# Projection stage: scale and shift moved to ScalarE behind the transposes, the gate multiply moved to GpSimd

## The chip, the cores and the metric

The kernel runs as one program on one core of a Trainium2 chip. A core has TensorE (matmuls and transposes, PE in the profile), VectorE (DVE), ScalarE (ACT), GpSimd (POOL), a queue that issues transfers (SyncE, SP) and 16 DMA engines. The metric is the device time of one execution in microseconds; the time of a kernel is the median of its runs.

## The reference

Two transformer layers over 4096 tokens of 256 channels, in float32. Layer 0 is a linear attention and a mixture of 8 experts, of which each token takes 2; layer 1 is a softmax attention with 16 heads and rotary positions, and a product-key memory. Each half of a layer has a modulation: six vectors of 256 per batch element, computed from a condition.

```python
x = x + gb * _L0_ffn_ref(h, ...)                 # end of layer 0: gate times the experts' output
mod = (_silu(L1_c) @ L1_wmod).reshape(L1_c.shape[0], 6, 1, -1)
sa, ca, ga, sb, cb, gb = (mod[:, 0], mod[:, 1], ...)
h = _layernorm(x, axis=-1) * (1 + ca) + sa       # scale 1+ca and shift sa, one value per channel
qkv = (h @ Wqkv).reshape(b, l, 3, H, DH)         # and then q and k are rotated
```

The lines above are what the stage in question computes: the experts' outputs are weighted, summed, multiplied by the gate and added to the tokens; the tokens are normalised, scaled and shifted; and they are projected to q, k and v.

## The kernel before

The program runs stages one after the other: modulation, linear attention (two stages), routing, experts, `stage_project`, `stage_attention`, and the product-key memory. The change lies in `stage_project`, with small edits in `stage_modulation` and `stage_attention`.

`stage_project` works on NG = 8 groups of G = 4 tiles of 128 tokens. For one group g:

- GpSimd gathers the 8 blocks of expert outputs (`gather`, L1131) when VectorE has copied the addresses (`ask`, L1151). There are two buffers, so group g + 2 is asked for when group g has been mixed.
- ScalarE multiplies the first expert's rows by their weights (`mix_first`, L1259), VectorE adds the second's (`mix_second`, L1160) and multiplies the sum by the gate into `c_upd` (L1165).
- `residual` on VectorE adds `c_upd` to the tokens (L1171) and takes mean and variance (L1174, L1177). ScalarE takes the square root (`deviation`, L1269). VectorE inverts it (L1181), normalises (L1184, four instructions), multiplies by the scale (L1190) and adds the shift (L1194).
- TensorE transposes the result `c_h` (L1327, eight transposes), and ScalarE copies it out of PSUM to `c_hT` (L1273).
- For each of the four tiles s, TensorE projects to q and k (L1339, `project`) and to v (L1344). VectorE rotates q and k (`rotate`, L1201 to L1207: three products that read PSUM, and a sum). TensorE transposes the rotated tile (`turn_channels`, L1334). There is one PSUM bank for q and k, so the projection of tile s + 1 waits until tile s has been rotated: in this kernel for `rot_ready`, the end of the sum L1207.
- ScalarE writes the high part of the four blocks of transposed q and k (`high`, L1287), VectorE the remainders (`remainders`, L1221), and SyncE stores both. In groups 2 and 6 ScalarE also keeps two blocks (L1291), and in groups 3 and 7 there is a difference of them (L1216, L1295, L1225).

The order on every engine is written out by hand. VectorE runs, for group g, with group g + 1 prepared in between: rotate tile 0, mix_second(g + 1), rotate tile 1, residual(g + 1), rotate tile 2, normalise and shift (g + 1), rotate tile 3, remainders(g). ScalarE: v of tile 0, mix_first(g + 1), v of tiles 1 and 2, deviation(g + 1), v of tile 3, the copy of hT(g + 1), high(g). TensorE: project tiles 0 to 3 with the transposes of the tile before behind each, then the transposes of `c_h` for g + 1, then those of tile 3. The stage starts when four loads have landed (`w_in`): gates, modulation, Wqkv and the rotary table, issued by SyncE one after the other (L1111 to L1115).

In `stage_attention` VectorE sets `t_peak` to a low value (L1559), and GpSimd writes constants into `t_k` (L1537) and `t_v` (L1539).

Of the kernel before, what the change touches and what calls it, by code (L numbers as in the profile page):

```python
# [23 lines left out]
P = 128  # L24
# [76 lines left out]
def stage_modulation(k):  # L101
    nc, io = k.nc, k.io
    with ExitStack() as ctx:
# [16 lines left out]
        dve_steps, row_ready, row_out, bc_in = sem("m_dve"), sem("m_row"), sem("m_rowout"), sem("m_bc")  # L120
        with nc.Block() as block:
            @block.sync
            def _(sp):
# [3 lines left out]
                for l in range(2):  # L127
# [7 lines left out]
                             k.modrow_dram[0].rearrange("b m d -> (b m d)").partition_broadcast(P)).then_inc(bc_in, 16)  # L135
                sp.wait_ge(row_ready, 2)
                sp.dma_start(k.modrow_dram[1], row[:, 1, :, :]).then_inc(row_out, 16)
                sp.wait_ge(row_out, 32)
                sp.wait_ge(bc_in, 16)
# [930 lines left out]
def stage_project(k):  # L1070
    nc, io = k.nc, k.io
    with ExitStack() as ctx:
# [9 lines left out]
        std = sb("c_std", [P, G])  # L1082
        xn = sb("c_xn", [P, G, D])
        h = sb("c_h", [P, G, D])
# [14 lines left out]

        w_in, steps, sl_ready, mix_used = sem("c_w"), sem("c_steps"), sem("c_sl"), sem("c_mu")  # L1100
        y_in = [sem(f"c_yin{u}") for u in range(2)]
        stats_ready, std_ready, h_ready = sem("c_st"), sem("c_std"), sem("c_h")
# [5 lines left out]
        with nc.Block() as block:  # L1108
            @block.sync
            def _(sp):  # L1110
# [4 lines left out]
                sp.dma_start(rope[:].rearrange("p a t d -> p (a t) d"), io["rope"].rearrange("a (t p) d -> p (a t) d", p=P)).then_inc(w_in, 16)  # L1115
                sp.nop().then_inc(parts_out, 16 * 2 * DC)
# [13 lines left out]
            def _(pool):  # L1130
# [7 lines left out]

                gather(0, 0)
                gather(0, 1)  # L1140
                for i in range(0, NG // 2 - 1):
                    for u in range(2):
                        gather(i + 1, u)

            @block.vector
            def _(dve):
                o = Order(dve, steps)
                V = nc.vector
                mod = lambda g, t, m: t[:, bass.ds(g // GB, 1), m, :].to_broadcast([P, G, D])
# [5 lines left out]
                def mix_second(i, u, more):  # L1155

                    g = i * 2 + u
                    dve.wait_ge(first_ready, (g + 1) * G)
                    for s in range(G):
                        o.mark(V.scalar_tensor_tensor(mix[:, s, :], Y[:, u, s, 1, :], k.wts[:, 1, bass.ds(g * G + s, 1)],  # L1160
                                                      mix[:, s, :], ALU.mult, ALU.add))
                    o.settle()
                    if more:
                        ask(g + 2, u)
                    V.tensor_tensor(upd[:], mix[:], gb0[:, bass.ds(g // GB, 1), :].to_broadcast([P, G, D]), ALU.mult).then_inc(mix_used, 1)  # L1165
# [13 lines left out]
                def normalise(g):  # L1179
# [3 lines left out]
                    for s in range(G):  # L1183
                        o.mark(V.tensor_scalar(xn[:, s, :], k.x[:, bass.ds(g * G + s, 1), :], mv[:, s, 0:1], std[:, s:s + 1],  # L1184
                                               ALU.subtract, ALU.mult))

                def shift(g):

                    o.settle()
                    o.mark(V.tensor_tensor(xn[:], xn[:], mod(g, k.mods, CA), ALU.mult))  # L1190
                    o.settle()
# [37 lines left out]
                dve.wait_ge(w_in, 64)  # L1229
                FRONT = G + 1 + G + 1 + G + 1  # L1230
                TURN = FRONT + 3 * G
                mix_second(0, 0, True)
                residual(0)
                normalise(0)
                shift(0)

                def group(i, u, ahead, more):
# [10 lines left out]
                    if ahead:  # L1248
                        normalise(g + 1)
                        shift(g + 1)  # L1250
# [7 lines left out]
            def _(act):  # L1258
# [11 lines left out]

                def turned(g):
                    act.wait_ge(hT_done, g + 2)
# [996 lines left out]
```

## Time and profile before

| | us |
|---|---|
| median of 3 runs | 2759.06 |
| the runs | 2758.99, 2759.06, 2766.68 |
| the profiled execution | 2755.65 |
| its span on the core | 2753.9 |
| busy in the span: TensorE, VectorE, ScalarE, GpSimd | 2344.6, 1943.2, 1506.6, 469.0 |

In the tables of the profile a group of instructions has its line, engine and operation, what it writes and reads, how often it ran, its busy time in us, the mean duration of one in ns, and the idle time of the engine right before it with what ended that idle time. In a timeline the columns are the start in us, the duration in us (of a run of like instructions, where there are several), engine, line and operation; the number in brackets is the idle time of the engine ahead of it.

### The profile page before, as it was taken

The page shows a single profiled execution, that of the slowest core. Times are in us where ns is not written, and L with a number is a line of the kernel's source. Part 1 is how long each engine was busy: PE and PEld are TensorE (multiplying, and loading weights), DVE is VectorE, ACT ScalarE, POOL GpSimd, SP SyncE. Part 2 cuts the span into 40 slices and gives each one's busy share as a digit, 9 for nine tenths or more (in the row PEclk, how much of TensorE's full clock was granted, in tenths as well). Part 3 has the DMA queues.
Part 4 walks back from the last instruction along what each step waited for, and adds up shares of the span by engine and source line. Part 5 has one row for each costly group of instructions (what it writes and reads, how often), then busy time and mean ns, then how long its engine had stood idle before and what let it go on. Part 6 is the DMA issues. An engine that isn't in the chain of part 4 may idle for free. (4 is left out here: it accounts for less than half of the span.)

```text
span 2753.9 us, 35840 instructions
## 1 busy us (share of the span) xinstructions
PE 2344.6 (85%) x12378; PEld 1207.6 (44%) x12378; DVE 1943.2 (71%) x4510; ACT 1506.6 (55%) x1980; POOL 469.0 (17%) x468
## 2 busy tenths in 40 slices
PE   5968699999956646999999999999999999677886
PEld 2658566666633322333333333333333333245554
DVE  4647733333328857888888888888888887298996
ACT  1114211111112222888888888888888888555552
POOL 0013121111144210000000000000000000077775
PEclk8975579999979985999999999999999999899998
DMA  5136301111143344133233323323332330177776
GB/s 177 69 107 230 103 27 47 46 45 46 45 111 107 138 132 57 31 61 61 39 53 61 54 39 60 61 45 47 61 53 40 60 59 11 60 220 234 247 228 179
DMA packets 126140, 244.47 MB, mean 89 GB/s; under 512 B 28902, under 2 KB 69350, under 8 KB 119562
## 3 DMA queue, kind: packets, MB, share of 16 engines
q1 hardware_dynamic: 88682, 147.77, 23.4%
q0 software_dynamic: 27056, 85.09, 10.6%
q10 hardware_dynamic: 10224, 9.31, 1.0%
q8 instruction: 102, 1.67, 0.3%
q14 instruction: 76, 0.62, 0.1%
HBM read 187.67 MB, written 53.37 MB: 88 GB/s over the span
## 5 line engine op out<-in xcount | busy, mean ns | idle before, releaser
L1574 DVE TENSOR_REDUCE t_peak<-t_mx_ps 128x2 f32<-128x1024 f32 (+1 forms) x896 | 936.3, 1069 | 189.3 <-PE t_mx_ps L1671 178.5
L1634 ACT ACTIVATE t_p<-t_sT_ps 128x1024 f32<-128x1024 f32 x1024 | 991.6, 1022 | 127.2 <-PE t_sT_ps L1696 127.1
L1671 PE MATMUL t_mx_ps<-t_k,t_q 48*128 48x512 f32 x1792 | 504.0, 442 | 87.4 <-DVE t_peak L1574 87.4
L1707 PE MATMUL t_pv_ps<-t_p,t_v 128*32 128x512 f32 x4096 | 546.4, 605 | 0.7 <-ACT t_p L1634 0.6
L1696 PE MATMUL t_sT_ps<-t_q,t_k 50*128 50x512 f32 x2048 | 485.9, 440 | 13.3 <-DMA t_q<-t_negT 8.9
L1696 PEld LDWEIGHTS t_sT_ps<-t_q,t_k 50*128 50x128 f32 x2048 | 205.2, 185 | 350.3 <-ACT t_p L1634 281.3
L1671 PEld LDWEIGHTS t_mx_ps<-t_k,t_q 48*128 48x128 f32 x1792 | 221.0, 190 | 303.8 <-DVE t_peak L1574 233.9
L1871 POOL DMA_INDIRECT p_Y<-in_L_table_dram,p_sl x256 | 254.8, 995 | 224.8 <-DVE p_sl L1956 148.7
L1543 POOL COPY t_v<-v 128x256 f32<-128x256 f32 x32 | 12.7, 400 | 1211.5 <-PE t_pv_ps L1707 1211.5
L1038 DVE TENSOR_TENSOR e_fuse<-e_u_ps,e_silu 128x512 f32<-128x512 f32 x71 | 49.1, 691 | 204.2 <-PE e_u_ps L972 204.2
L1642 ACT ACTIVATE t_gain<-t_sT_ps 128x1024 f32<-128x1024 f32 x128 | 131.0, 1023 | 101.3 <-PE t_sT_ps L1671 101.3
L1570 DVE CUSTOM_DVE_ANT_0 t_sums<-t_mx_ps,t_gain 128x512 f32<-128x512 f32 x256 | 174.1, 680 | 0.0
L1707 PEld LDWEIGHTS t_pv_ps<-t_p,t_v 128*32 128x32 f32 x4096 | 80.8, 108 | 182.9 <-issue 181.3
L2136 PE MATMUL p_out_ps<-p_Y,p_diag 128*128 128x256 f32 x512 | 127.1, 405 | 31.9 <-ACT p_diag L2063 31.7
L1016 ACT COPY e_y<-e_y_ps 128x256 f32<-128x256 f32 x71 | 26.4, 372 | 202.4 <-PE e_y_ps L981 202.4
L972 PE MATMUL e_g_ps<-wg,e_xT 128*128 x284 | 136.1, 602 | 0.4 <-issue 0.3
L981 PE MATMUL e_y_ps<-wd,e_fuseT 128*128 x568 | 134.3, 379 | 0.9 <-DVE e_fuseT L1042 0.9
L972 PE MATMUL e_u_ps<-wu,e_xT 128*128 x284 | 134.3, 595 | 0.0
L2136 PEld LDWEIGHTS p_out_ps<-p_Y,p_diag 128*128 128x128 f32 x512 | 102.8, 204 | 65.6 <-ACT p_diag L2063 44.3
L941 POOL DMA_INDIRECT e_x<-h_dram,e_sl x73 | 68.8, 943 | 354.6 <-DVE e_sl L1046 351.7
L2126 PE MATMUL p_sim_ps<-wsim,p_hT 128*128 128x512 f32 x256 | 119.3, 611 | 11.4 <-ACT p_hT L2047 11.4
L981 PEld LDWEIGHTS e_y_ps<-wd,e_fuseT 128*128 128x128 f32 x568 | 107.9, 190 | 45.5 <-issue 34.6
(219 smaller groups left out, 2663.4 us busy)
## 6 DMA issues: line engine op xcount, KB each, us to landing
t_q<-qk_dram SPq DMA_DIRECT2D x192, 128.0 KB, 4.9
t_k<-qk_dram SPq DMA_DIRECT2D x192, 128.0 KB, 7.6
qk_dram<-c_parts SPq DMA_DIRECT2D x32, 512.0 KB, 3.7
ys_dram<-e_y ACTq DMA_DIRECT2D x71, 128.0 KB, 1.7
od_dram<-t_o SPq DMA_DIRECT2D x128, 64.0 KB
od<-od_dram SPq DMA_DIRECT2D x16, 512.0 KB, 5.8
t_kd<-kd_dram SPq DMA_DIRECT2D x192, 32.0 KB, 7.7
x_res<-in_L_attn_x_dram SPq DMA_DIRECT2D x1, 4096.0 KB, 21.1
```

The costliest lines, as they stand in the source:

```text
L972: mm = nc.tensor.matmul(ps[:], XT[:, w, c, :], weight[:, bass.ds(e, 1), c, :], start=(c == 0), stop=(c == DC - 1))
L981: mm = nc.tensor.matmul(y_ps[:, 0:D], fuseT[:, c, :], k.wd[:, bass.ds(e, 1), c, :], start=(c == 0), stop=(c == FC - 1))
L1570: nc.vector.tensor_tensor_reduce(sums[:], mx_ps[:, 2, :], gain[:, jm % 2, GAINING.index(tile), :], 1.0, LOWEST, ALU.add, ALU.max, peak[:, ...
L1574: nc.vector.reduce_max(peak[:, w, at:at + count], mx_ps[:, 0:2, :] if count == 2 else mx_ps[:, 2:3, :], AX.X).then_inc(mx_read, 1)
L1634: nc.scalar.activation(probs[:, kt % 2, hf * 1024:(hf + 1) * 1024].rearrange("p (j n) -> p j n", n=512), sT_ps[:, slot], ACT.Exp).then_inc ...
L1642: nc.scalar.activation(gain[:, jm % 2], sT_ps[:, slot], ACT.Relu).then_inc(e_done, 1)
L1671: return nc.tensor.matmul(to, q[half:half + ROWS, u, m * P:(m + 1) * P], keys[half:half + ROWS, u], start=True, stop=True)
L1696: mm = nc.tensor.matmul(sT_ps[:, slot, j, :], kk[half:half + ROWS + PARTS, u, kt * P:(kt + 1) * P], q[half:half + ROWS + PARTS, u, qb * 51 ...
L1707: mm = nc.tensor.matmul(pv_ps[j * VW:(j + 1) * VW, :], v[:, u, kt, :], probs[:, kt % 2, j * 512:(j + 1) * 512], start=(kt == 0), stop=(kt ...
L1871: nc.gpsimd.indirect_dma_start(Y[:, u, j, :], None, io["L1_table"], bass.IndirectOffsetOnAxis(ap=sl[:, u, j:j + 1], axis=0)).then_inc(y_in ...
L2126: mm = nc.tensor.matmul(sim_ps[:, u % 2, n * 512:(n + 1) * 512], hT[:, c, u * P:(u + 1) * P], k.wsim[:, c, n * 512:(n + 1) * 512], start=( ...
L2136: mm = nc.tensor.matmul(out_ps[:, 0:D], diag[:, v % 2, j, :], Y[:, v, j, D:], start=(j == 0), stop=(j == PH - 1))
```

## The change

The diff does five things.

- The normalisation goes from VectorE to ScalarE, as an ACTIVATE with a scale (1/std) and a bias (-mean/std) per token. VectorE computes that bias, one instruction on 128x4 (`inverse`).
- Scale and shift of the modulation are applied after the transposes, where a channel is a partition: the copy of hT out of PSUM becomes two ACTIVATEs of 128x512 with a scale and a bias per partition. Their values come by four loads of 256 single numbers each (`modT`), which the stage waits for at its start. `c_h`, and the two VectorE instructions on 128x1024 that made it, are gone.
- Gate times mix (`c_upd`) of groups 2 to 7 goes to GpSimd, ahead of the gather that it issues at that point. Groups 0 and 1 stay on VectorE.
- TensorE projects tile s + 1 when the three products have read tile s (`qk_read`), and no longer after the sum.
- Semaphores are merged: in the modulation stage, and in the attention stage, where the initial value of `t_peak` is now written by GpSimd, behind its six writes into `t_k`.

```diff
+                for a, m in enumerate((SA, CA)):
+                    for b in range(B):
+                        sp.dma_start(modT[:, a, b, :], k.modrow_dram[1][b, m, :].rearrange("(c p) -> p c", p=P), allow_slow_non_contiguous=True).then_inc(w_in, 16)
...
+                def update(g):
+                    pool.wait_ge(second_ready, (g + 1) * G)
+                    pool.wait_ge(stats_ready, g * G)
+                    nc.gpsimd.tensor_tensor(upd[:], mix[:], gb0[:, g // GB:g // GB + 1, :].to_broadcast([P, G, D]), ALU.mult).then_inc(mix_used, 1)
...
+                for g in range(NG):
+                    if g >= ON_VECTOR:
+                        update(g)
+                    if g + 2 < NG:
+                        gather((g + 2) // 2, g % 2)
...
-                def normalise(g):
+                def inverse(g):
                     dve.wait_ge(std_ready, g + 1)
                     o.mark(V.reciprocal(std[:], std[:]))
                     o.settle()
-                    for s in range(G):
-                        o.mark(V.tensor_scalar(xn[:, s, :], k.x[:, bass.ds(g * G + s, 1), :], mv[:, s, 0:1], std[:, s:s + 1],
-                                               ALU.subtract, ALU.mult))
-
-                def shift(g):
-
-                    o.settle()
-                    o.mark(V.tensor_tensor(xn[:], xn[:], mod(g, k.mods, CA), ALU.mult))
-                    o.settle()
-
-                    dve.wait_ge(hT_done, g + 1)
-                    V.tensor_tensor(h[:], xn[:], mod(g, k.mods, SA), ALU.add).then_inc(h_ready, 1)
+                    V.scalar_tensor_tensor(minus[:], mv[:, :, 0], -1.0, std[:], ALU.mult, ALU.mult).then_inc(minus_ready, 1)
...
-                    o.mark(V.tensor_tensor(t2[:, :, HALF:], qk[:, :, 0:HALF], tab(1, HALF, DH), ALU.mult))
+                    V.tensor_tensor(t2[:, :, HALF:], qk[:, :, 0:HALF], tab(1, HALF, DH), ALU.mult).then_inc(qk_read, 1)
                     o.settle()
+                    dve.wait_ge(qk_read, g * G + s + 1)
...
+                def normalise(g):
+                    act.wait_ge(minus_ready, g + 1)
+                    act.wait_ge(hT_done, g + 1)
+                    for s in range(G):
+                        nc.scalar.activation(xn[:, s, :], k.x[:, bass.ds(g * G + s, 1), :].rearrange("p o d -> p (o d)"), ACT.Identity,
+                                             bias=minus[:, s:s + 1], scale=std[:, s:s + 1]).then_inc(xn_ready, 1)
+
                 def turned(g):
                     act.wait_ge(hT_done, g + 2)
-                    nc.scalar.copy(hT[:], hT_ps[:]).then_inc(hT_ready, 1)
+                    for c in range(DC):
+                        nc.scalar.activation(hT[:, c, :], hT_ps[:, c, :], ACT.Identity, bias=modT[:, 0, g // GB, c:c + 1],
+                                             scale=modT[:, 1, g // GB, c:c + 1]).then_inc(hT_ready, 1)
...
                     if ahead:
                         deviation(g + 1)
+                        normalise(g + 1)
                     values(g, 3)
...
-                    pe.wait_ge(h_ready, g + 1)
+                    pe.wait_ge(xn_ready, (g + 1) * G)
...
-                        pe.wait_ge(rot_ready, g * G + s)
+                        pe.wait_ge(qk_read, g * G + s)
                         project(g, s)
                         turn_channels(g, s - 1)
```

## Rows read from the trace of the kernel before

**Rows 1.** The page: VectorE in 40 slices of the span.

```profile
DVE  4647733333328857888888888888888887298996
```

**Rows 2.** Stretches, groups 2 and 6: length, busy by engine, granted clock, DMA.

```profile
876.54:899.27 22.73, 14.15 (x56) 8.51 (x56) 20.45 (x43) 7.41 (x18) 9.50 (x8) 1.00 0.43 148
...
969.82:992.89 23.07, 15.85 (x56) 9.24 (x56) 20.47 (x43) 7.05 (x16) 0.00 (x0) 0.93 0.26 101
```

**Rows 3.** Timeline of VectorE through group 2.

```profile
880.43 1.22 DVE L1165 TENSOR_TENSOR c_upd<-c_mix,c_gb 128x1024 f32<-128x1024 f32 x1
881.56 0.68 DVE L1201 TENSOR_TENSOR c_t<-c_qk_ps,c_rope 128x512 f32<-128x512 f32 x1
...
882.94 0.69 DVE L1207 TENSOR_TENSOR c_rot<-c_t 128x512 f32<-128x512 f32 x1
...
886.66 0.66 DVE L1201 TENSOR_TENSOR c_t<-c_qk_ps,c_rope 128x512 f32<-128x512 f32 x1
...
888.74 0.18 DVE L1181 RECIPROCAL c_std<-c_std 128x4 f32<-128x4 f32 x1
...
892.78 0.68 DVE L1201 TENSOR_TENSOR c_t<-c_qk_ps,c_rope 128x512 f32<-128x512 f32 x1
...
896.33 2.04 DVE L1221 SCALAR_TENSOR_TENSOR c_parts<-c_T_ps,c_parts 128x512 fp32r<-128x512 f32 x3 [1.48 <-ACT c_parts L1287]
```

**Rows 4.** Timeline of TensorE around the transposes of group 3.

```profile
888.76 1.98 PE L1339 MATMUL c_qk_ps<-c_wqkv,c_hT 128*128 128x512 f32 x4 [1.79 <-DVE c_rot L1207]
...
891.45 0.60 PE L1334 MATMUL c_T_ps<-ident,c_rot 128*128 128x128 f32 x4
892.91 1.09 PE L1327 MATMUL c_hT_ps<-ident,c_h 128*128 128x128 f32 x8 [0.87 <-DVE c_h L1194]
```

**Rows 5.** Timeline of ScalarE at the same place.

```profile
894.04 1.01 ACT L1273 COPY c_hT<-c_hT_ps 128x1024 f32<-128x1024 f32 x1 [2.02 <-PE c_hT_ps L1327]
```

**Rows 6.** Timeline of TensorE, projections of groups 6 and 7.

```profile
972.04 3.10 PE L1339 MATMUL c_qk_ps<-c_wqkv,c_hT 128*128 128x512 f32 x4 [2.81 <-DVE c_rot L1207]
...
995.10 1.96 PE L1339 MATMUL c_qk_ps<-c_wqkv,c_hT 128*128 128x512 f32 x4 [3.35 <-DVE c_rot L1207]
999.30 1.98 PE L1339 MATMUL c_qk_ps<-c_wqkv,c_hT 128*128 128x512 f32 x4 [0.94 <-DVE c_rot L1207]
```

**Rows 7.** Timeline, all engines: VectorE in group 7; TensorE's first of `stage_attention`.

```profile
1001.39 0.69 DVE L1201 TENSOR_TENSOR c_t<-c_qk_ps,c_rope 128x512 f32<-128x512 f32 x1 [2.15 <-PE c_qk_ps L1339]
...
1035.32 0.79 PE L1671 MATMUL t_sT_ps<-t_kd,t_q 48*128 48x512 f32 x2 [26.91 <-DMA t_k<-qk_dram]
```

**Rows 8.** Waits in the stage: who waits for whom, total us, times, longest us.

```profile
DVE c_t L1201 <- PE c_qk_ps L1339: 16.7, 9, 6.9
```

**Rows 9.** Groups of instructions on ScalarE, shapes kept apart.

```profile
L332 ACT ACTIVATE a_qT<-q_ps,bq 128x512 f32<-128x512 f32 x16 | 10.1, 683 | 18.7 <-PE q_ps L360 18.7
```

**Rows 10.** Timeline of the second linear attention stage, all engines.

```profile
257.12 2.35 POOL L508 TENSOR_TENSOR x_res<-x_res,b_beta 128x1024 f32<-128x1024 f32 x1
...
259.05 0.30 ACT L624 ACTIVATE b_std<-b_mv,eps 128x4 f32<-128x4 f32 x1 [2.26 <-DVE b_mv L540]
259.12 0.38 DVE L547 SCALAR_TENSOR_TENSOR b_shift<-b_mv,b_std 128x4 f32<-128x4 f32 x1
...
259.53 2.07 ACT L630 ACTIVATE b_xn<-x_res,b_shift,b_std 128x256 f32<-128x256 f32 x4 [0.18 <-DVE b_shift L547]
259.62 0.16 DVE L547 SCALAR_TENSOR_TENSOR b_shift<-b_mv,b_std 128x4 f32<-128x4 f32 x1
```

**Rows 11.** Timeline at the start of `stage_project`: the last load's issue, ScalarE's first.

```profile
793.22 0.47 SPq L1115 DMA_DIRECT2D c_rope<-in_rope_dram  x1
...
809.25 1.70 ACT L1265 ACTIVATE c_mix<-c_y,wts 128x256 f32<-128x256 f32 x4 [19.56 <-PEq L1320]
```

**Rows 12.** DMA issues: tensors, count, KB each, median us from issue to landing.

```profile
c_wqkv<-in_L_Wqkv_dram SPq DMA_DIRECT2D x1, 768.0 KB, 12.6
c_rope<-in_rope_dram SPq DMA_DIRECT2D x1, 256.0 KB, 15.9
bq<-in_L_attn_bq_dram SPq DMA_DIRECT2D x2, 0.5 KB, 3.4
```

More of the change, by code:

```diff
@@ L1082, in stage_project @@
         std = sb("c_std", [P, G])
+        minus = sb("c_minus", [P, G])
         xn = sb("c_xn", [P, G, D])
-        h = sb("c_h", [P, G, D])
+        modT = sb("c_modT", [P, 2, B, DC])
         hT = sb("c_hT", [P, DC, GT])
@@ L1098, in stage_project @@
         HALF = DH // 2
+        ON_VECTOR = 2
         w_in, steps, sl_ready, mix_used = sem("c_w"), sem("c_steps"), sem("c_sl"), sem("c_mu")
         y_in = [sem(f"c_yin{u}") for u in range(2)]
[L1102 removed]
+        stats_ready, std_ready, minus_ready, xn_ready = sem("c_st"), sem("c_std"), sem("c_minus"), sem("c_xnr")
+        second_ready, qk_read = sem("c_second"), sem("c_qkr")
         hT_done, hT_ready, first_ready = sem("c_hT"), sem("c_hTr"), sem("c_first")
@@ L1159, in mix_second @@
                     for s in range(G):
-                        o.mark(V.scalar_tensor_tensor(mix[:, s, :], Y[:, u, s, 1, :], k.wts[:, 1, bass.ds(g * G + s, 1)],
-                                                      mix[:, s, :], ALU.mult, ALU.add))
-                    o.settle()
+                        V.scalar_tensor_tensor(mix[:, s, :], Y[:, u, s, 1, :], k.wts[:, 1, bass.ds(g * G + s, 1)],
+                                               mix[:, s, :], ALU.mult, ALU.add).then_inc(second_ready, 1)
+                    if more or g < ON_VECTOR:
+                        dve.wait_ge(second_ready, (g + 1) * G)
                     if more:
                         ask(g + 2, u)
-                    V.tensor_tensor(upd[:], mix[:], gb0[:, bass.ds(g // GB, 1), :].to_broadcast([P, G, D]), ALU.mult).then_inc(mix_used, 1)
+                    if g < ON_VECTOR:
+                        V.tensor_tensor(upd[:], mix[:], gb0[:, bass.ds(g // GB, 1), :].to_broadcast([P, G, D]), ALU.mult).then_inc(mix_used, 1)
                 def residual(g):
@@ L1228, in _ @@
                 ask(1, 1)
-                dve.wait_ge(w_in, 64)
-                FRONT = G + 1 + G + 1 + G + 1
-                TURN = FRONT + 3 * G
+                dve.wait_ge(w_in, 128)
+                FRONT = 1 + G + 1
+                TURN = FRONT + 2 * G
                 mix_second(0, 0, True)
                 residual(0)
-                normalise(0)
-                shift(0)
+                inverse(0)
                 def group(i, u, ahead, more):
@@ L1309, in group @@
                     high(g)
+                act.wait_ge(w_in, 128)
                 mix_first(0, 0)
                 deviation(0)
+                normalise(0)
                 turned(0)
@@ L1318, in _ @@
             def _(pe):
-                pe.wait_ge(w_in, 64)
+                pe.wait_ge(w_in, 128)
                 pe.nop().then_inc(mix_used, 1)
@@ L1538, in _ @@
                 pool.wait_ge(ones_ready, 2 * SLOTS)
-                nc.gpsimd.memset(v[:, :, :, DH:], 1.0).then_inc(v_ones, 1)
+                nc.gpsimd.memset(peak[:], LOWEST).then_inc(ones_ready, 1)
+                pool.wait_ge(ones_ready, 2 * SLOTS + 1)
+                nc.gpsimd.memset(v[:, :, :, DH:], 1.0).then_inc(ones_ready, 1)
                 def copy_v(n, u):
```

28 lines of the change are left out of this document (10 added, 18 removed).

## The prediction

> **What bounds the kernel now.** The page first. TensorE is the busiest engine over the run, but the stage of the change lies in slices 11 to 14 (counted from 0), and VectorE is at 8, 8, 5 and 7 tenths around there [rows 1]. The stage has to be read by itself. I cut it at the first product of tile 0 of each group (L1201), so that a stretch is one pass of the loop. Groups 2 and 6 take 22.73 and 23.07 us, of which VectorE is busy 20.5 and TensorE 14 to 16 [rows 2]. The timeline of VectorE in group 2 has one long gap, 1.48 us ahead of the remainders [rows 3]. So VectorE bounds every group but the last, which prepares nothing and is a ping-pong between the one q/k bank and the rotation: 999.30 - 995.10 = 4.2 us a tile [rows 6]. The stages run one after the other on this core, so what this loop gains the kernel gains.
>
> The reader should see three pieces, each from one L1201 to another: tile 0 to tile 2 is 886.66 - 876.54 = 10.12 us (two rotations, mix, gate, residual), tile 2 to tile 3 is 6.12, tile 3 to the next group is 899.27 - 892.78 = 6.49 [rows 2, 3] (in groups without the kept blocks it is 0.5 less).
>
> **Tile 2 to tile 3: -2.6 us a group.** Of the 4.04 us from 888.74 to 892.78 VectorE keeps the reciprocal, 0.2 [rows 3], and gains one 128x4 instruction, 0.16 [rows 10]. With the rotation (886.66 to 888.74) the piece would be 2.5 us by VectorE alone. But the next thing is late: the projection of tile 3. It may start when the three products have read the bank, 1.40 us after tile 2 starts (as from 881.56 to 882.94 [rows 3]), takes 1.98, and 0.11 later VectorE has it (999.30 + 1.98 = 1001.28, first product at 1001.39 [rows 6, 7]). That makes 3.5 us, and 6.12 - 3.5 = 2.6 saved.
>
> **Tile 3 to the next group: +1.0.** What VectorE gives up now stands in a chain over three engines. From the start of tile 2: rotation, reciprocal and bias to 2.55; the four normalising ACTIVATEs 2.07 [rows 10] to 4.7; the eight transposes 1.09 [rows 4] to 5.9; the two ACTIVATEs out of PSUM. For these the nearest row has one pointer operand and 683 ns [rows 9]; the plain copy of both halves is 1.01 us [rows 5]. Bounds 1.0 and 1.8; I take 1.45, by the row of 683 and a little for the second operand. That ends at 7.35, which is 3.85 after the start of tile 3 at 3.5. In group 2 the copy ended 2.27 after it (894.04 + 1.01 - 892.78). ScalarE writes the high parts behind it, and VectorE's gap of 1.48 [rows 3] waits for the first of them. The transposes of tile 3 stand behind the eight in TensorE's queue, but end at 3.05, ahead of ScalarE. First high part at 4.5 after tile 3's start, where the remainders started at 3.55 (896.33): +1.0. The copy of v of tile 3 also waits behind the normalisation; nobody needs its bank before the next group.
>
> By the Trainium skill (ScalarE: Activation LUTs, What ACT_TABLE_LOAD costs) a 128xN ACTIVATE takes 186 ns + 0.833 ns a column, each pointer operand adds about 93 ns, and neighbours overlap by 93 ns. An estimate by that page is 2 x 0.80 - 0.09 = 1.5 us; the sum would move by 0.05 us a group.
>
> **Tile 0 to tile 2: -0.2.** L1165 leaves VectorE, 1.22 us [rows 3]. On GpSimd the same shape takes 2.35 us [rows 10]. It starts when the mix ends, 3.8 us after tile 0's start, and ends at 6.2. VectorE meanwhile rotates tile 1 from 3.85 on and would be ready for the residual at 5.95. But the sum L1207 reads two SBUF operands. Of two instances of L547, which reads two as well, the one that starts while GpSimd's product (257.12 + 2.35 = 259.47) runs takes 0.38 us and ends at 259.50, the other takes 0.16 [rows 10]; six of its 16 instances are like the first. It looks held until GpSimd is done. Then L1207 runs from 6.2 to 6.9, the residual (3.0 us) starts at 6.95 and tile 2 at 9.95. Against 10.12 that is -0.2; without the hold it is 9.25, -0.9. I take the hold.
>
> The Trainium skill (SBUF — State Buffer, Who interferes with whom) has a VectorE instruction with two SBUF inputs contend with a GpSimd instruction that reads SBUF, the later one blocked until the first ends. By that rule the trace agrees: 0.38 against 0.16 us.
>
> GpSimd's queue: the gather of group g + 2 now stands behind the product and starts 2.4 us late. GpSimd is busy 9.5 us with its eight transfers [rows 2], and ScalarE reads them nearly two groups, some 38 us, after the request. That cover hides it; without it each group would pay 2.4 us.
>
> **Slow projections of before: -2 in all.** A projection takes 1.98 us at the full clock of 2.4 GHz; group 6's took 3.10, partly at 1.2 GHz, behind an idle gap of 2.81 us, group 7's 1.96 behind 3.35 [rows 6]. VectorE waited for projections 16.7 us in all [rows 8]: 6.9 before the first tile, 3 x 2.15 in the last group [rows 7], and 3.3 in the five slow ones. The new hand-over starts these 0.7 us earlier, which takes about 2 of the 3.3.
>
> **New slow projections: +4.2.** TensorE's gaps move. Ahead of tile 1 the gap shrinks to about 1.9. Ahead of tile 3 it grows from 1.79 [rows 4]: the projection of tile 2 starts at 5.25 and with v and transposes takes 3.3 (888.76 to 892.05 [rows 4]) to 8.55; that of tile 3 starts at 9.95 + 1.4 = 11.35, a gap of 2.8. From group 1's tile 1 on no gap under 2.5 us had a slow projection behind it, and of those of 2.8 and more about two in three had. A slow one brings tile 3 at 5.3 instead of 3.5, of which the chain through ScalarE absorbs a part: +1.4 each. Three of seven: +4.2; bounds 0 and 9.8.
>
> **Last group: -2.1.** 4.2 us a tile becomes 1.40 + 1.98 + 0.11 = 3.5, three times.
>
> **Start: +1.3.** ScalarE's first instruction is released by TensorE's L1320, which stands behind the four loads; the rotary table lands last, 793.22 + 15.9 = 809.1 [rows 11, 12]. So four more loads behind it count in full. The table's 4096 pieces of 64 bytes landed some 3.7 us after Wqkv, which was issued half a us ahead of it and took 12.6 [rows 12]; a quarter as many pieces would be 0.9. The two loads of 128 single numbers took 3.4, latency included [rows 12]. I take 2.5; bounds 0.9 and 27 (below). From there ScalarE's 2.1 + 1.45 stand for VectorE's 3.8 and the copy's 1.0, -1.2 us.
>
> **At no cost:** Sqrt and Identity alternate on ScalarE without a table load between them [rows 10]. GpSimd's write to `t_peak` precedes the attention stage's first product, which waits for loads until 1035 [rows 7]. Merged semaphores wait for what was waited for anyway.
>
> **The sum.** 7 x (-2.6 + 1.0) = -11.2; 6 x -0.2 = -1.2; slow projections -2 and +4.2; last group -2.1; start +1.3. Together -11.0 us. Against the profiled execution: 2755.65 - 11.0 = 2744.7. That execution was 3.4 us below the median of the runs shown, so the forecast of a median is 2759.06 - 11 = 2748.
>
> **Rivals.** *No hold, and tile 3 at full clock*: -0.7 x 6 and -4.2 more, 19.4 us saved, 2739.7. For it: a gap of 3.35 us passed at full clock [rows 6]. Against it: L547 [rows 10].
>
> *TensorE's clock becomes the bound*: every tile 3 is projected at the lower clock, 9.8 instead of 4.2. 5.4 us are left: 2753.7, no difference that can be told. For it: TensorE works in bursts with a gap of 2.8 in every group. Against it: the granted clock was 1.00 through group 2 [rows 2].
>
> *The strided loads hold the start* (slower side): 1024 single numbers are eight times the 128 of `bq`; going one after another at 3.4 us each [rows 12] they would start the stage 27.2 us late, 24.7 over my value: 2772.7. It decides from a delay of about 22 us. Against it: the 4096 pieces of the table took far less [rows 12].
>
> The Trainium skill (DMA: Bandwidth & Descriptors, Rules for kernel authors) has a strided last dimension lowered to one descriptor per element and advises against it; it speaks for this rival, and no row here has 256 such numbers in one load.
>
> **How the numbers follow.** A difference under 0.3% (8.3 us) can't be told from none with this kernel. Forecast, 8 to 15 us saved: 0.50. First rival, 15 to 22: 0.22. Clock-bound, 2 to 8: 0.23. Loads: 0.05. Faster 0.72, same 0.23, slower 0.05. The range leaves out the loads and the tips of the others: 2737 to 2756.
>
> **What the profile will show.** Right: tile 3 starts 3.5 us after tile 2, with VectorE waiting for L1339; a gap of about 2.4 ahead of the remainders; L1207 of tile 1 at about 1.4 us instead of 0.69 in six groups; two ACTIVATEs in 1.45; groups of 20.4 to 21 us; ScalarE's first at about 811.7. Wrong: a landing of `modT` far behind the table, GpSimd's product well over 2.35 us, groups above 22 us.

## The result, and the profile after

| | before | after |
|---|---|---|
| median, us | 2758.99 (5 runs) | 2741.16 (5 runs) |
| lowest to highest | 2752.36 to 2766.68 | 2736.83 to 2744.86 |
| profiled execution | 2755.65 | 2744.86 |
| its span | 2753.9 | 2743.1 |

The ratio is 0.9936, with a 95% interval of 0.992 to 0.9952: 17.8 us between the medians. The forecast was 11 us saved, 2748, and a range of 2737 to 2756. So the time lies in the range, and the change gives more than half as much again as my sum. 17.8 us is in the bin of 15 to 22 that I had given to the first rival (0.22) and not in that of the forecast (8 to 15, 0.50).

The span of the profiled execution fell by only 10.8 us. To see what belongs to the change I cut both profiles at the same events. "Stage" is from the issue of the first load, the gates, to the first product of `stage_attention`; "start" is from that issue to ScalarE's first instruction, "front" from there to tile 0 of group 0, "loop" from there to tile 3 of group 7, "tail" the rest of the stage.

| us | before | after | difference |
|---|---|---|---|
| until the first load's issue | 791.83 | 789.27 | -2.6 |
| start | 17.42 | 19.72 | +2.3 |
| front | 19.36 | 18.16 | -1.2 |
| loop | 177.00 | 158.11 | -18.9 |
| tail | 29.71 | 29.80 | +0.1 |
| stage | 243.49 | 225.79 | -17.7 |
| attention (to the first load of its result) | 1307.38 | 1308.04 | +0.7 |
| product-key memory, to the end | 411.20 | 420.00 | +8.8 |

The stage gives what the medians give. The last line is a difference between two executions: all later profiles, before_again's too, have 414 to 417 there, whatever their stage.

Stretches of the changed kernel, groups 2 and 6 (columns as in [rows 2]):

```profile
870.74:891.40 20.66, 14.24 (x56) 8.52 (x56) 16.47 (x37) 10.22 (x23) 10.32 (x9) 1.00 0.48 163
952.87:973.51 20.64, 14.24 (x56) 8.53 (x56) 16.48 (x36) 9.98 (x22) 2.34 (x1) 1.00 0.30 111
```

Both groups keep two blocks and took 22.73 and 23.07 us before [rows 2]. VectorE is busy 4.0 us less in each, and the group is only 2.1 to 2.4 us shorter: VectorE no longer fills it. Where it waits shows in its timeline through group 2 (as [rows 3]):

```profile
870.74 0.68 DVE L1207 TENSOR_TENSOR c_t<-c_qk_ps,c_rope 128x512 f32<-128x512 f32 x1
...
872.92 1.67 DVE L1175 SCALAR_TENSOR_TENSOR c_mix<-c_y,wts,c_mix 128x256 f32<-128x256 f32 x4
...
874.71 0.68 DVE L1207 TENSOR_TENSOR c_t<-c_qk_ps,c_rope 128x512 f32<-128x512 f32 x1
...
876.16 1.42 DVE L1214 TENSOR_TENSOR c_rot<-c_t 128x512 f32<-128x512 f32 x1
877.61 1.23 DVE L1188 TENSOR_TENSOR x_res<-x_res,c_upd 128x1024 f32<-128x1024 f32 x1
...
880.60 0.66 DVE L1207 TENSOR_TENSOR c_t<-c_qk_ps,c_rope 128x512 f32<-128x512 f32 x1
...
882.95 0.16 DVE L1200 SCALAR_TENSOR_TENSOR c_minus<-c_mv,c_std 128x4 f32<-128x4 f32 x1
884.00 0.69 DVE L1207 TENSOR_TENSOR c_t<-c_qk_ps,c_rope 128x512 f32<-128x512 f32 x1 [0.89 <-PE c_qk_ps L1359]
...
888.48 2.03 DVE L1228 SCALAR_TENSOR_TENSOR c_parts<-c_T_ps,c_parts 128x512 fp32r<-128x512 f32 x3 [2.35 <-ACT c_parts L1304]
```

Three things are to be seen. Tile 3 starts 884.00 - 880.60 = 3.40 us after tile 2, and VectorE waits 0.89 us for its projection. The gap ahead of the remainders is 2.35 instead of 1.48 us. And the sum of tile 1, L1214, takes 1.42 us where it takes 0.69 for the other tiles. GpSimd's timeline explains the last:

```profile
874.67 2.36 POOL L1151 TENSOR_TENSOR c_upd<-c_mix,c_gb 128x1024 f32<-128x1024 f32 x1 [8.82 <-DVE c_mix L1175]
```

GpSimd's product ends at 877.03, the sum at 877.58. ScalarE's timeline in the same group has the chain that took the place of VectorE's work:

```profile
883.15 2.08 ACT L1282 ACTIVATE c_xn<-x_res,c_minus,c_std 128x256 f32<-128x256 f32 x4 [2.13 <-DVE c_minus L1200]
885.13 0.35 ACT L1294 COPY v<-c_v_ps 128x256 f32<-128x256 f32 x1
886.41 1.45 ACT L1289 ACTIVATE c_hT<-c_hT_ps,c_modT 128x512 f32<-128x512 f32 x2 [0.93 <-PE c_hT_ps L1347]
887.75 1.57 ACT L1304 ACTIVATE c_parts<-c_T_ps 128x512 fp32r<-128x512 f32 x3
```

The two ACTIVATEs out of PSUM take 1.45 us and the high parts follow at once. Last, the start. SyncE's timeline, the last two lines of its loads:

```profile
790.66 0.47 SPq L1118 DMA_DIRECT2D c_rope<-in_rope_dram  x1
791.18 14.96 SPq L1122 DMA_DIRECT2D c_modT<-modrow_dram  x4
```

SyncE needs 15 us to issue four loads of 1 KB. ScalarE's first instruction comes at 808.99 in this profile, 19.72 us after the gates' issue at 789.27 and 0.20 us after the last of the four has landed (808.79). Before the change it came at 809.25 [rows 11], 17.42 us after the issue at 791.83.

### The profile page after: what moved, and what is told of

It is laid out like the page before. It is cut to its first block and busy times, and to the rows that moved or that the text cites. A ratio compares the mean times of both kernels' runs of the same rounds, so it can differ in the third digit from the quotient of the medians.

```text
span 2743.1 us, 35866 instructions
## 1 busy us (share of the span) xinstructions
PE 2347.1 (86%) x12378; PEld 1211.1 (44%) x12378; DVE 1911.9 (70%) x4463; ACT 1526.3 (56%) x2020; POOL 484.1 (18%) x475
## 3 DMA queue, kind: packets, MB, share of 16 engines
q8 instruction: 102, 1.67, 0.3%
## 5 line engine op out<-in xcount | busy, mean ns | idle before, releaser
L2147 PE MATMUL p_sim_ps<-wsim,p_hT 128*128 128x512 f32 x256 | 119.7, 613 | 11.2 <-ACT p_hT L2068 11.2
```

The costliest lines, as they stand in the source:

```text
L2147: mm = nc.tensor.matmul(sim_ps[:, u % 2, n * 512:(n + 1) * 512], hT[:, c, u * P:(u + 1) * P], k.wsim[:, c, n * 512:(n + 1) * 512], start=( ...
```

## The experiments

All stage times below are of one profile of each kernel, cut as above. "2>3" and "3>n" are sums over groups 0 to 6 of the pieces from tile 2 to tile 3 and from tile 3 to the next group, "0>2" of the piece from tile 0 to tile 2. The ratios in the last column are each against executions of the kernel before that were taken along with that kernel's, with the 95% interval.

| us | start | 0>2 | 2>3 | 3>n | group 7, tile 0 to 3 | stage | runs against before |
|---|---|---|---|---|---|---|---|
| before | 17.42 | 76.56 | 43.08 | 44.64 | 12.72 | 243.49 | |
| before_again | 17.40 | 76.57 | 43.06 | 44.61 | 12.73 | 243.77 | 0.9999 (0.9986 to 1.0012) |
| after | 19.72 | 71.07 | 25.28 | 50.01 | 11.75 | 225.79 | 0.9936 (0.992 to 0.9952) |
| control | 19.37 | 70.17 | 26.19 | 50.72 | 10.55 | 225.34 | 0.9946 (0.9929 to 0.9962) |
| gate_on_vector | 19.65 | 72.65 | 24.84 | 52.09 | 10.55 | 227.82 | 0.9947 (0.993 to 0.9963) |
| wait_for_sum | 19.87 | 72.08 | 29.22 | 48.63 | 13.50 | 231.71 | 0.9971 (0.9961 to 0.9981) |
| handover_alone | 18.26 | 72.45 | 43.57 | 44.74 | 11.75 | 238.92 | 0.9997 (0.9987 to 1.0006) |
| loads_apart | 17.50 | 70.79 | 23.79 | 50.23 | 10.55 | 221.34 | 0.9936 (0.9921 to 0.995) |
| gate_in_pieces | 19.37 | 73.00 | 26.49 | 51.79 | 11.76 | 231.41 | 0.9959 (0.9944 to 0.9973) |
| half_on_vector | 19.16 | 70.88 | 28.32 | 45.49 | 10.55 | 221.20 | 0.9929 (0.9915 to 0.9943) |
| both | 16.46 | 70.11 | 30.64 | 47.72 | 10.56 | 222.77 | 0.9925 (0.9913 to 0.9937) |
| gap_filled | 19.67 | 70.49 | 23.77 | 50.23 | 11.78 | 224.32 | 0.9926 (0.9909 to 0.9944) |
| half_filled | 19.56 | 71.11 | 24.50 | 45.89 | 11.75 | 220.67 | 0.991 (0.9889 to 0.9931) |
| both_filled | 16.57 | 70.23 | 24.39 | 45.90 | 11.75 | 216.66 | 0.9889 (0.9873 to 0.9904) |

**control** and **before_again**: no edit.

> The changed kernel again, unedited, to see what repeats. I call the stage the stretch from the issue of its first load (the gates) to the first product of the attention stage: 243.5 us in the profile of before, 225.8 in the profile of after, 17.7 less. Theory (the stage is deterministic but for the projections at the lower clock, and what else differs between executions lies in other stages): the stage is 225.8 within 2 us. Rival (the 6.7 us that my forecast missed are luck of one execution): the stage comes out nearer to 232.

> The kernel before, unedited, for a second profile of its stage. handover_alone's stage was 238.9 us in its profile, 4.6 less than in the profile of before, while its runs were not faster than those of before. Theory A (the profile of before had more projections at the lower clock than usual, and part of the 4.6 is that): the stage comes out at 240 to 242. Theory B (the hand-over really takes 4.6 off and the runs hide it): 243.5 within 0.7.

The stage of the changed kernel repeats within half a us, and the stage of before within 0.3, down to the same slow projections (seven over 2.1 us in each profile, of nearly the same lengths). So 17.7 us is what the change gives there, my missing 6.7 us are not luck, and theory A on before's profile is wrong: it is no unusual one. What varies is elsewhere: the attention stage took 1304.9 to 1313.9 us in the profiles of all kernels here, the last stage 411 to 420. So the runs say less than the stage does: control's medians are 14.0 us apart (2760.1 and 2746.11), with an interval of 10.5 to 19.6, and my 11 us lie in it as well as 17.7.

**gate_on_vector**: the gate multiply of all groups on VectorE.

```diff
-        ON_VECTOR = 2
+        ON_VECTOR = NG
```

> The gate multiply of all groups back on VectorE, the rest as changed. Theory (VectorE's sum of tile 1 is held until GpSimd's product ends, so moving the product gained about nothing): tile 0 to tile 2 takes 10.1 instead of 9.87 us in groups 1 to 6, the stage is 1 to 2 us longer than in the changed kernel, and the sum of tile 1 (L1214) is back at 0.69 us. Rival (the product on GpSimd is a real saving of 0.9 us a group): the stage is 5 us or more longer.

Tile 0 to tile 2 took 10.19 to 10.27 us in groups 1 to 6 instead of 9.85 to 9.87. The sum L1214 takes 0.69 us in all tiles again. The stage is 2.0 us longer than after and 2.5 longer than control. That is a little over the upper end that the theory gave and half of the rival's least. Moving the multiply to GpSimd is worth 0.4 us a group, a third of its 1.22 us on VectorE. The runs can't tell it (0.9947 against control's 0.9946).

**gate_in_pieces**: GpSimd's product as four instructions.

```diff
-                    nc.gpsimd.tensor_tensor(upd[:], mix[:], gb0[:, g // GB:g // GB + 1, :].to_broadcast([P, G, D]), ALU.mult).then_inc(mix_used, 1)
+                    for s in range(G):
+                        m = nc.gpsimd.tensor_tensor(upd[:, s, :], mix[:, s, :], gb0[:, g // GB, :], ALU.mult)
+                    m.then_inc(mix_used, 1)
```

> GpSimd's gate multiply as four instructions of 128x256 in place of one of 128x1024, the rest as changed. Theory (a VectorE instruction with two SBUF inputs is held until GpSimd's current instruction ends, as the rule of the Trainium skill, SBUF - State Buffer, Who interferes with whom, has it): the sum L1214 of tile 1 starts after the piece that is running and takes 0.7 to 1.3 us instead of 1.42 to 1.61; GpSimd is held by it for 0.7 in turn, so the residual starts no earlier, and the stage is the same or 1 to 3 us longer by the extra starts. Rival (the sum is slowed by shared bandwidth, not held): its duration stays near 1.4.

GpSimd's timeline in group 2 (now with the first transfer of the gather behind it), then VectorE's:

```profile
876.81 3.23 POOL L1152 TENSOR_TENSOR c_upd<-c_mix,c_gb 128x256 f32<-128x256 f32 x4 [7.54 <-DVE c_mix L1177]
880.19 2.04 POOL L1142 DMA_INDIRECT c_y<-ys_dram,c_sl  x1 [0.15 <-issue]
```

```profile
878.29 1.16 DVE L1216 TENSOR_TENSOR c_rot<-c_t 128x512 f32<-128x512 f32 x1
880.14 1.23 DVE L1190 TENSOR_TENSOR x_res<-x_res,c_upd 128x1024 f32<-128x1024 f32 x1 [0.69 <-POOL c_upd L1152]
```

The sum took 1.02 to 1.16 us in groups 1 to 4 and 0.69 in groups 5 and 6. In group 2 it ends at 879.45 while GpSimd is still at work until 880.04, and VectorE then waits 0.69 us for the product. With one instruction the sum ended only 0.55 us after GpSimd's end. Here it ends 0.54 us after the third piece (878.18 to 878.91), the one that was running when it started; in groups 5 and 6 it ends 0.56 us after the piece in which it started. The piece that follows takes 1.17 us (878.87 to 880.04) where the three before it take 0.73: it is held in its turn. The hold therefore lasts to the end of an instruction of GpSimd's, not to the end of its work: it is a lock and not shared bandwidth. By the rule of the Trainium skill (SBUF — State Buffer, Who interferes with whom) the later one waits for the whole instruction; these two profiles agree. The stage is 5.6 us longer than after, more than the 1 to 3 that I allowed: 0.4 us in each of six groups, and most of the rest from three projections of tile 3 at the lower clock (0.5, 1.6 and 0.6 us in "2>3", where after has one of 1.5) and what they delay.

**wait_for_sum**: the old hand-over of the q/k bank in the changed kernel.

```diff
-                        pe.wait_ge(qk_read, g * G + s)
+                        pe.wait_ge(rot_ready, g * G + s)
```

> TensorE waits for the sum of the rotation again before it projects the next tile, the rest as changed. Theory (after the change the piece from tile 2 to tile 3 is bound by the hand-over of the one q/k bank): that piece grows by 0.7 us in 7 groups, the last group by 0.7 for each of 3 tiles, together 7 us, and where GpSimd holds the sum of tile 1 TensorE waits longer but VectorE has its residual to do, so nothing is added there; 7 to 9 us in all. Rival (VectorE's instructions still bound the loop and the hand-over is worth little in the steady groups): 2 to 3 us, in the last group alone.

VectorE in group 3, the first products of tile 2 and of tile 3:

```profile
903.20 0.66 DVE L1207 TENSOR_TENSOR c_t<-c_qk_ps,c_rope 128x512 f32<-128x512 f32 x1
...
907.37 0.69 DVE L1207 TENSOR_TENSOR c_t<-c_qk_ps,c_rope 128x512 f32<-128x512 f32 x1 [1.67 <-PE c_qk_ps L1359]
```

4.17 us instead of 3.40, in all seven groups: +0.77, as the theory has it. VectorE waits 1.67 us instead of 0.89. The following piece gets 0.23 us shorter, since part of the delay is absorbed by the chain through ScalarE. Together with the last group (13.50 against 10.55 in control, one slow projection in it) the stage is 6.4 us longer than control's, just under the 7 to 9 expected and far over the rival's 2 to 3. Of it 7 x (0.77 - 0.23) = 3.8 us come from the groups ahead of the last and 3 x 0.77 = 2.3 from the last. The runs show it too: the ten are 2748.67 to 2758.71 us, control's four, taken beside them, 2743.05 to 2746.94; the intervals of the ratios (0.9961 to 0.9981 and 0.9929 to 0.9962) just touch.

**handover_alone**: only the new hand-over, in the kernel before (and one semaphore of the modulation stage merged, to make room).

```diff
-                    o.mark(V.tensor_tensor(t2[:, :, HALF:], qk[:, :, 0:HALF], tab(1, HALF, DH), ALU.mult))
+                    V.tensor_tensor(t2[:, :, HALF:], qk[:, :, 0:HALF], tab(1, HALF, DH), ALU.mult).then_inc(qk_read, 1)
                     o.settle()
+                    dve.wait_ge(qk_read, g * G + s + 1)
...
-                        pe.wait_ge(rot_ready, g * G + s)
+                        pe.wait_ge(qk_read, g * G + s)
```

> The kernel before with nothing but the earlier hand-over (TensorE projects when the three products have read the bank), and a merged semaphore of the modulation stage to make room. Theory (without the work taken off VectorE the hand-over gains only in the last group, 2.1 us, and in the waits for slow projections, 3 us at most): the stage goes from 243.5 to 239 to 241. Rival (the hand-over is a good part of the gain by itself): 235 or less.

"2>3" is unchanged (43.57 us): there VectorE has its own work and TensorE is early. "0>2" falls by 4.1 us. TensorE's timeline in group 2 shows why that is not for want of slow projections:

```profile
874.05 3.39 PE L1339 MATMUL c_qk_ps<-c_wqkv,c_hT 128*128 128x512 f32 x4 [2.08 <-DVE c_t L1202]
...
884.19 3.36 PE L1339 MATMUL c_qk_ps<-c_wqkv,c_hT 128*128 128x512 f32 x4 [1.86 <-DVE c_t L1202]
```

The granted clock is 0.55 and 0.57 in these two, and 1.00 in the gaps ahead of both and through the projection of tile 2 between them (1.98 us). There are eleven slow ones in the stage instead of seven. But they start 0.7 us earlier, and here nobody waits: 874.05 + 3.39 is 877.44, and tile 1 starts at 877.65 when VectorE gets to it. I had put the gain of the earlier start at 2 us; it is 4. The stage itself, at 238.9, is at the lower end of what the theory gave (239 to 241), far from the rival's 235. It is 4.6 to 4.9 us shorter than in the two profiles of before, yet the runs are not faster: 0.9987 to 1.0006, at most 3.6 us. The attention stage took 1311.6 us in this profile and 1307.4 and 1307.9 in the two of before. The same kernel can differ by as much there: 1308.0 in after, 1312.0 in control. Whether it is chance here or something that the earlier stage leaves behind stays open.

**loads_apart**: the single numbers on a semaphore of their own (two of the modulation stage are merged to make room).

```diff
-                        sp.dma_start(modT[:, a, b, :], ..., allow_slow_non_contiguous=True).then_inc(w_in, 16)
+                        sp.dma_start(modT[:, a, b, :], ..., allow_slow_non_contiguous=True).then_inc(mod_in, 16)
...
-                act.wait_ge(w_in, 128)
                 mix_first(0, 0)
                 deviation(0)
                 normalise(0)
+                act.wait_ge(mod_in, 64)
```

> The four loads of single numbers count on a semaphore of their own, which ScalarE waits for only ahead of its first two ACTIVATEs out of PSUM, the rest as changed. Theory (these loads hold ScalarE's first instruction by 2.3 us): from the issue of the first load to ScalarE's first instruction 17.4 us as before the change instead of 19.7, and the stage is 2.3 us shorter, as they have landed long before they are needed. Rival (the rotary table's own landing is what grew, pushed back by the others): 19.7 stays.

The start is 17.50 us, 1.9 to 2.2 less than in control and after. The stage is 4.0 to 4.5 us shorter, and 1.5 to 2.4 of that is "2>3": no projection of tile 3 was slow in this profile. The runs can't separate it from control (0.9936 against 0.9946).

**half_on_vector**: the second half of the channels out of PSUM by VectorE, the first half by ScalarE as it was.

```diff
+                def turned_half(g):
+                    dve.wait_ge(hT_done, g + 2)
+                    V.tensor_scalar(hT[:, 1, :], hT_ps[:, 1, :], modT[:, 1, g // GB, 1:2], modT[:, 0, g // GB, 1:2], ALU.mult, ALU.add).then_inc(hT_ready, 1)
...
                     rotate(g, 3)
+                    if ahead:
+                        turned_half(g + 1)
                     remainders(g)
...
-                    for c in range(DC):
+                    for c in range(1):
```

> Scale and shift of the second half of the channels applied out of PSUM by VectorE (one instruction of 128x512 ahead of the remainders), the first half by ScalarE, the rest as changed. Theory (tile 3 to the next group is bound by the chain transposes, two ACTIVATEs, high part, and VectorE idles 2.3 us there): the chain is shorter by one ACTIVATE, 0.7 us, in 7 groups and once in front; the stage is 4.5 to 6 us shorter. Rival (VectorE's own work is the bound there): VectorE gets 0.7 us more, and the stage is the same or longer.

"3>n" falls from 50.0 (after) to 45.5: 0.7 us in a plain group, 6.18 against 6.88. The chain is the bound there, as the theory says. But "2>3" rises by 3.0, so the stage is 4.1 to 4.6 us shorter at the low end of what was expected. VectorE's timeline in group 3:

```profile
904.33 0.69 DVE L1207 TENSOR_TENSOR c_t<-c_qk_ps,c_rope 128x512 f32<-128x512 f32 x1 [2.44 <-PE c_qk_ps L1366]
...
906.58 0.81 DVE L1219 TENSOR_SCALAR c_hT<-c_hT_ps,c_modT 128x512 f32<-128x512 f32 x1
```

And TensorE's at the same place:

```profile
900.76 3.54 PE L1366 MATMUL c_qk_ps<-c_wqkv,c_hT 128*128 128x512 f32 x4 [2.58 <-DVE c_t L1209]
```

VectorE waits 2.44 us instead of 0.89 for a projection that runs mostly at 1.2 GHz behind a gap of 2.58 us: the granted clock is 0.95 in the gap and 0.55 in the projection. It is so in three of seven groups. The runs can't tell this kernel from the changed one.

**both**: that half, and an earlier start (the single numbers right after the gates; `mods`, which this stage no longer reads, last; TensorE's first signal to ScalarE no longer behind the loads).

```diff
                 sp.dma_start(gb0[:], ...).then_inc(mod_in, 16)
+                for a, m in enumerate((SA, CA)):
+                    for b in range(B):
+                        sp.dma_start(modT[:, a, b, :], ...).then_inc(mod_in, 16)
                 sp.dma_start(wqkv[:], ...).then_inc(w_in, 16)
                 sp.dma_start(rope[:]..., ...).then_inc(w_in, 16)
+                sp.dma_start(k.mods[:]..., ...).then_inc(parts_out, 16)
...
-                pe.wait_ge(w_in, 128)
                 pe.nop().then_inc(mix_used, 1)
                 pe.nop().then_inc(hT_done, 1)
+                pe.wait_ge(w_in, 32)
```

> Half of the channels on VectorE as in half_on_vector, and an earlier start: the single numbers are loaded right after the gates, the layer's modulation vectors last (group 0's high parts wait for them), TensorE lets ScalarE start without waiting for any load, and each engine waits for what it uses. Theory (the start is bound by loads that the first instructions don't need, and after that by the gather, whose first eight transfers are issued by 9.7 us and land 3 to 6 us later): ScalarE's first instruction at 14 to 16 us instead of 19.7 after the first load's issue; together with the half on VectorE the stage is 215 to 217 us, some 9 to 10 shorter than in the changed kernel. Rival (gather and loads share the DMA engines, and what is taken from one wait is added to the other): the start is at 17 or later, and the stage is 218 or more.

SyncE's timeline and then ScalarE's:

```profile
789.89 2.00 SPq L1117 DMA_DIRECT2D c_modT<-modrow_dram  x4
...
792.96 6.39 SPq L1121 DMA_DIRECT2D mods<-modrow_dram  x1
```

```profile
805.93 1.70 ACT L1278 ACTIVATE c_mix<-c_y,wts 128x256 f32<-128x256 f32 x4 [18.62 <-DMA c_y<-ys_dram,c_sl]
```

Issued first, the four loads take 2.00 us to issue instead of 14.96. ScalarE now starts at 16.46 us, released by the gather: between the theory's 14 to 16 and the rival's 17. The stage, 222.8 us, misses the 215 to 217, and lies where the rival put it (218 or more), though not for the rival's reason alone: "2>3" has 30.64 us, with slow projections of tile 3 in five of seven groups.

**gap_filled**, **half_filled**, **both_filled**: 12 transposes of the identity on TensorE ahead of the projection of tile 3, into a PSUM tile that the transposes behind it overwrite; in the changed kernel, in half_on_vector and in both.

```diff
                     for s in range(1, G):
+                        if s == G - 1 and ahead:
+                            for _ in range(12):
+                                nc.tensor.transpose(hT_ps[:, 0, 0:P], k.ident[:], k.ident[:])
```

> The changed kernel with 12 transposes of the identity into the PSUM tile of hT, on TensorE in its gap of 2.6 us ahead of the projection of tile 3, in seven groups; the transposes that follow overwrite them. Theory (a projection of tile 3 at 1.2 GHz comes from the idle gap ahead of it): the fill takes about 1.7 us of the gap, no projection of tile 3 is slow, tile 2 to tile 3 is 3.40 in all groups, and the stage is 223 to 224.5 us, 1 to 2 less than in the changed kernel, which had one slow in its profile. Rival (the clock falls whatever TensorE does, or the fill delays the projection): slow ones remain, or the piece is longer than 3.4 in all groups.

> half_on_vector with the same fill. It had three slow projections of tile 3 in seven groups (3.4 to 3.6 us instead of 1.98), and its stage was 221.2 us. Theory (the gap is the cause, and they cost 1.4 to 1.6 us each in tile 2 to tile 3): none is left and the stage is 216 to 217.5 us. Rival (they come from something else): 220 or more.

> The kernel both (half of the channels on VectorE, early start) with the same fill. Its profile had four slow projections of tile 3 and a stage of 222.8 us. Theory: none is left; 222.8 less 6.1 in tile 2 to tile 3 and less 1 to 2 in the pieces behind them, 214 to 216 us, and a run is 10 us shorter than the changed kernel's, 0.990 of the kernel before or a little above. Rival (the clock's loss moves to other projections, ahead of tiles 1 and 2): 219 or more.

TensorE's timeline of gap_filled in group 2:

```profile
877.04 1.47 PE L1376 MATMUL c_hT_ps<-ident 128*128 128x128 f32 x12
879.79 1.99 PE L1359 MATMUL c_qk_ps<-c_wqkv,c_hT 128*128 128x512 f32 x4 [1.28 <-DVE c_t L1209]
```

The fill takes 1.47 us, and the gap falls from 2.59 to 1.28. In gap_filled tile 2 to tile 3 is 3.39 to 3.40 us in all seven groups; in the other two the same holds but for group 0, with 4.12 and 4.02. There the projection of tile 2 is slow (3.53 and 3.43 us), and the fill itself then delays tile 3: half_on_vector had as slow a one there (3.68) and 3.40 us without the fill. Over three kernels none of the 18 groups from 1 to 6 has a slow one at tile 3, where control and after had one of six each, half_on_vector three and both four (its fifth, and one more of control's, are in group 0). The idle gap ahead of the projection is the cause, and what it costs at tile 3 is shown: 28.32 - 24.50 = 3.8 us in half_on_vector, 6.3 in both. In the runs this is clear of noise for both alone: 0.9913 to 0.9937 without the fill, 0.9873 to 0.9904 with it. gap_filled can't be told from the changed kernel, and the intervals of half_on_vector and half_filled overlap.

The rival is not empty, though. In half_filled the stage came out at 220.67, over the 216 to 217.5 and in the rival's region, in part because other projections were slow. TensorE's timeline in group 4:

```profile
909.77 3.75 PE L1366 MATMUL c_qk_ps<-c_wqkv,c_hT 128*128 128x512 f32 x4 [3.16 <-DVE c_t L1209]
```

That is tile 1, behind a gap of 3.16 us where the long group 3 ends, and VectorE waited 0.6 us for it; the last group lost 1.2 us in the same way, group 0's tile 3 the 0.7 us above, and tail and start were 1.5 us longer. both_filled missed its 214 to 216 by 0.7 us: the last group again (11.75 against 10.56). Its stage is 9.1 us shorter than after's, and it is the fastest of all: 2729.51 us median of 5 runs, 0.9889 of before with 0.9873 to 0.9904, clear of the changed kernel's 0.992 to 0.9952.

## Why the prediction was right, and where not

Each row sets a term of the sum against the profiles of before and after.

| term | forecast, us | measured |
|---|---|---|
| tile 2 to 3 and tile 3 to the next group, with slow projections of tile 3 | -11.2 + 4.2 = -7.0 | -17.8 + 5.4 = -12.4 |
| tile 0 to tile 2, with the slow projections of before | -1.2 - 2 = -3.2 | -5.5 |
| last group | -2.1 | -1.0 |
| start and front | +1.3 | +2.3 - 1.2 = +1.1 |
| tail | 0 | +0.1 |
| sum | -11.0 | -17.7 |

Of the 6.7 us that the sum lacked, 2.9 lie in the new slow projections, 2.0 in those of before (with what group 0 gained), 1.4 in the piece from tile 3 on, 1.1 in that from tile 2 to tile 3, and some 0.5 in the gate and the start; the last group gave 1.1 less than forecast. So the range held the result with most terms too cautious, and no large error was cancelled by another.

**Tile 2 to tile 3: right.** 3.5 us was forecast, bound by the projection; it is 3.40 in six groups, with VectorE waiting for L1359. wait_for_sum shows that the hand-over is the bound: it adds 0.77 us, about the 0.69 that the sum takes. handover_alone shows that it was not before the change.

**New slow projections: the step that failed.** I put +4.2 us on them, three of seven. In after there was one at tile 3, 4.93 us in place of 3.40; about 0.25 of its 1.5 us came back in the next piece, so the term measured +1.3. Control had two, of 4.15 and 5.07 us. The mechanism, a lower clock behind the gap ahead of tile 3, is shown by the fills. The term was mis-sized by 2.9 us: I had counted how often gaps of 2.8 us and more were followed by a slow one in the trace of before. The gap came out at 2.59, and how many fall differs from kernel to kernel, from none (loads_apart) to five of seven (both), with nearly the same gap; what decides between them stays open. The other half of my rule, that no gap under 2.5 us has a slow one behind it, is wrong: handover_alone has them behind 1.86 and 2.08.

**Slow projections of before: nearly half of the gain missed.** I took 2 us back of the 3.3 that VectorE waited. The piece from tile 0 to tile 2 shows 3.6 us over 10.12 in groups 1 to 6 of before (10.98 in group 1, 11.11 in group 4), and none after. Not all of that was waiting on the q/k bank: in group 1 VectorE waited 0.87 us ahead of the mix, for ScalarE's L1265. handover_alone alone brings 4.1 us there.

**Tile 3 to the next group: over-sized.** +7.0 forecast, +5.4 measured: 0.9 in groups 2, 4, 5 and 6, 0.7 in the first two (in group 1 behind the slow projection), 0.4 in group 3, where VectorE has the difference L1223 (1.23 us) to make ahead of the remainders and then waits only 0.21 us for the high part. The 1.45 us of the two ACTIVATEs is what I had taken. half_on_vector shows the chain to be the bound.

**Gate on GpSimd: right in kind.** -0.2 a group forecast, -0.25 against 10.12. The hold is there in all six groups (the sum takes 1.42 to 1.61 us in five of them and 0.86 in group 4), and gate_in_pieces shows it to be a lock. What I had not seen is that the same rotation costs VectorE 1.45 instead of 1.38 us up to the sum (874.71 to 876.16 against 881.56 to 882.94 [rows 3]). The sum now waits on a second semaphore, `qk_read`; handover_alone, with that wait and the work of before, has 10.26 us from tile 0 to tile 2 too, but no run parts the wait from the rest of that edit. Against 10.26 the move gives 0.4, as gate_on_vector measured.

**Start: right in size, other in kind.** +2.5 forecast, +2.3 measured. I had argued with the pieces that the DMA engines work off. What takes the time is SyncE's issue: the first of the four, right behind the rotary table, takes 13.43 us of the 14.96, and the other three land 2.7 to 3.1 us after their issue begins. The table landed 17.1 us after the gates' issue, as before (17.2). What the first one waits for no run shows; it is not the table's landing, which comes 1.8 us after the issue is through.

**Last group: right where the clock is.** 10.55 or 10.56 us in control and four others is the -2.1 forecast; after lost 1.2 of it to a slow projection.

**At no cost: as far as the profiles show.** The stage has one ACT_TABLE_LOAD of 1.28 us, at its start, before and after the change. The attention stage took 1307.4 us before and 1308.0 after.

**The rivals.** The first rival's number, 19.4 us saved, is nearer to the measured 17.8 than my 11. Its first half, no hold, is refuted by L1214; its second, tile 3 at full clock, held in six of seven groups of after and five of control. The clock as the bound: wrong for after, and nearly what happened to both, whose slow projections ate the gain of the earlier start. The strided loads: refuted in size, 2.3 us and not 27.

## What to carry to other kernels

When work is taken off the engine that fills a loop, look up what is late next before counting the gain: here TensorE's projection was next, and without handing over its PSUM bank at the last read, instead of at the end of the rotation, the same move gave 6 us less in this stage. An engine's work handed to another one gives only what the new chain leaves: the multiply gave a third of its 1.22 us, since VectorE's sum is held for up to 0.9 us by GpSimd's product. And where VectorE waits for TensorE, an idle gap of TensorE of 2 to 3 us ahead of that work can cost up to 1.8 us more, by the lower clock; filling it with transposes that nobody reads brought up to 6 us in this stage.

## What the runs showed of the hardware that I had not expected

- SyncE's issue of a load can stall: four loads of 256 single numbers took 14.96 us to issue behind four larger loads, 13.4 of them in one, and 2.00 us when of these only the gates stood ahead. The large load that came last was then the one that stalled (6.39 us).
- A projection that runs mostly at 1.2 GHz can come behind a gap of only 1.86 us (handover_alone, granted clock 1.00 in the gap and 0.57 in the projection), and one at 2.4 GHz behind 3.35 [rows 6].
- VectorE's instruction with two SBUF operands, held by GpSimd, ends 0.55 us after GpSimd's does, where it takes 0.69 us alone: less than a whole instruction is left when the hold ends. GpSimd's instruction behind it is held in turn: 1.17 us instead of 0.73 (gate_in_pieces).
